# A new order of work on every engine in the second stage of a two-layer kernel

## What was changed

It changes the numbers that the pieces `yield`, and so the order of the pieces on each of the four engines in a round. The masking of the Gram matrix (`inverse` on VectorE) becomes a chain `masked` of lag 2 in place of 3: it runs in the round of its Gram matrix, which TensorE now computes at step 12. The first squaring waits for `p` alone, and the wait for `t0` moves to the first update. On GpSimd the first bias addition of the feed-forward comes after its rstd. No operation is added, removed or changed in size.

```diff
--- before.py
+++ after.py
@@ -1005,7 +1005,7 @@
         HA = Steps(sem("heads_act"), "sq ynT")
         HE = Steps(sem("heads_pe"), "ynT z")
         FD = Steps(sem("ffn_dve"), "stats mv xhat t2 x2")
-        FP = Steps(sem("ffn_pool"), "x1b ve rstd")
+        FP = Steps(sem("ffn_pool"), "ve rstd x1b")
         FA = Steps(sem("ffn_act"), "h2T")
         FE = Steps(sem("ffn_pe"), "h2T f")
         VD = Steps(sem("value_dve"), "stats mv xm h")
@@ -1031,7 +1031,7 @@
         CE = Steps(sem("slots_pe"), "count gb")
         block = ctx.enter_context(nc.Block())
         hbank, fbank, vbank, sqbank, upbank, ebank, wbank, rbank = m.bank
-        CHAINS = dict(heads=0, ffn=1, value=2, gram=2, inverse=3, train=4, route=5, pick=5, settle=6, send=6)
+        CHAINS = dict(heads=0, ffn=1, value=2, gram=2, masked=2, inverse=3, train=4, route=5, pick=5, settle=6, send=6)
 
         def at(stream, t):
             return stream[:, bass.ds(t, 1), :].rearrange("p a c -> p (a c)")
@@ -1113,11 +1113,11 @@
                         send_tile(u)
 
             def heads(t, slot, turn):
-                yield 3
+                yield 2
                 if t:
                     pool.wait_ge(*HD("x1", t - 1))
                 pool.tensor_tensor(xb[:, :], at(m.x, t), m.wob[:, :], ALU.add).then_inc(HP["xb"], 1)
-                yield 4
+                yield 3
                 pool.wait_ge(*HD("s2", t))
                 pool.tensor_tensor(vh[:, :], s2[:, :], m.head_eps[:, :], ALU.add).then_inc(HP["vh"], 1)
                 pool.wait_ge(*HP("vh", t))
@@ -1125,15 +1125,15 @@
 
             def ffn(t, slot, turn):
                 yield 0
+                pool.wait_ge(*FD("mv", t))
+                pool.tensor_tensor(ve[0][:, :], mv[0][:, 1:2], m.eps[:, :], ALU.add).then_inc(FP["ve"], 1)
+                pool.wait_ge(*FP("ve", t))
+                pool.tensor_tensor(rstd[0][:, :], ve[0][:, :], m.half[:, 0:1], ALU.pow).then_inc(FP["rstd"], 1)
+                yield 4
                 pool.wait_ge(*HD("x1", t))
                 if begun(t, 1):
                     pool.wait_ge(*FD("x2", t - 1))
                 pool.tensor_tensor(x1b[:, :], x1[slot][:, :], m.bf[:, :], ALU.add).then_inc(FP["x1b"], 1)
-                yield 2
-                pool.wait_ge(*FD("mv", t))
-                pool.tensor_tensor(ve[0][:, :], mv[0][:, 1:2], m.eps[:, :], ALU.add).then_inc(FP["ve"], 1)
-                pool.wait_ge(*FP("ve", t))
-                pool.tensor_tensor(rstd[0][:, :], ve[0][:, :], m.half[:, 0:1], ALU.pow).then_inc(FP["rstd"], 1)
 
             def value(t, slot, turn):
                 yield 1
@@ -1162,10 +1162,10 @@
         def _(dve):
             def heads(t, slot, turn):
                 y = at(m.y, t)
-                yield 3
+                yield 6
                 dve.wait_ge(*HA("sq", t))
                 dve.tensor_reduce(s2[:, :], heads_of(sq[:, :]), AX.X, ALU.add).then_inc(HD["s2"], 1)
-                yield 9
+                yield 8
                 dve.wait_ge(*HP("rh", t))
                 dve.scalar_tensor_tensor(heads_of(yn[:, :]), spread(rh[:, :], HEAD), HEAD ** 0.5, heads_of(y),
                                          ALU.mult, ALU.mult).then_inc(HD["yn"], 1)
@@ -1188,14 +1188,14 @@
                        .then_inc(steps["xm"], 1)
 
             def ffn(t, slot, turn):
-                yield 2
+                yield 0
                 dve.wait_ge(*HD("x1", t))
                 norm(FD, 0, x1[slot][:, :], None, t)
-                yield 5
+                yield 4
                 dve.wait_ge(*FP("rstd", t))
                 dve.tensor_scalar(xhat[:, :], x1[slot][:, :], mv[0][:, 0:1], rstd[0][:, 0:1], ALU.subtract, ALU.mult)\
                    .then_inc(FD["xhat"], 1)
-                yield 14
+                yield 11
                 dve.wait_ge(*FE("f", t))
                 dve.tensor_tensor(t2[:, :], fbank[:, CH:2 * CH], m.mod[0][:, 5, :], ALU.mult).then_inc(FD["t2"], 1)
                 dve.wait_ge(*FD("t2", t))
@@ -1206,14 +1206,14 @@
                 yield 1
                 dve.wait_ge(*FD("x2", t))
                 norm(VD, 1, x2[slot][:, :], m.mod[1][:, 1, :], t)
-                yield 6
+                yield 5
                 dve.wait_ge(*VP("rstd", t))
                 dve.wait_ge(*VD("xm", t))
                 dve.scalar_tensor_tensor(h3[slot][:, :], xm[1][:, :], rstd[1][:, 0:1], m.mod[1][:, 0, :], ALU.mult,
                                          ALU.add).then_inc(VD["h"], 1)
 
-            def inverse(t, slot, turn):
-                yield 0
+            def masked(t, slot, turn):
+                yield 12
                 dve.wait_ge(*ME("g", t))
                 dve.scalar_tensor_tensor(
                     p0[:, :, :], sqbank[:, 0:P].rearrange("p (one s) -> p one s", one=1).to_broadcast([P, 2, P]),
@@ -1222,10 +1222,10 @@
                 dve.tensor_tensor(inv[slot][:, :], p0[:, 1, :], m.ident[:, :], ALU.add).then_inc(MD["t0"], 1)
 
             def train(t, slot, turn):
-                yield 7
+                yield 3
                 dve.wait_ge(*BE("xw", t))
                 dve.tensor_tensor(diff[:, :], ebank[:, 0:CH], m.bv[:, :], ALU.subtract).then_inc(BD["diff"], 1)
-                yield 15
+                yield 10
                 dve.wait_ge(*BE("y", t))
                 dve.tensor_tensor(t3[:, :], ebank[:, CH:2 * CH], m.mod[1][:, 2, :], ALU.mult).then_inc(BD["t3"], 1)
                 dve.wait_ge(*BD("t3", t))
@@ -1235,10 +1235,10 @@
                 dve.tensor_tensor(x3[slot][:, :], t3[:, :], x2[slot][:, :], ALU.add).then_inc(BD["x3"], 1)
 
             def route(t, slot, turn):
-                yield 10
+                yield 7
                 dve.wait_ge(*BD("x3", t))
                 norm(RD, 2, x3[slot][:, :], m.mod[1][:, 4, :], t)
-                yield 13
+                yield 9
                 dve.wait_ge(*RP("rstd", t))
                 dve.wait_ge(*RD("xm", t))
                 dve.scalar_tensor_tensor(at(m.y, t), xm[2][:, :], rstd[2][:, 0:1], m.mod[1][:, 3, :], ALU.mult, ALU.add)\
@@ -1344,7 +1344,7 @@
             then(dve.tensor_copy(masks[:, 0, :], m.earlier[:, :]))
             then(dve.tensor_copy(masks[:, 1, :], m.later[:, :]))
 
-            unrolled_pipeline(in_order(heads, ffn, value, inverse, train, route, pick, settle), TILES, S)
+            unrolled_pipeline(in_order(heads, ffn, value, masked, train, route, pick, settle), TILES, S)
 
             def by_block(ap):
                 return ap.rearrange("p (e one) -> p e one", one=1).to_broadcast([P, E, B])
@@ -1398,16 +1398,16 @@
                 return bank[:, 0:CH].rearrange("p (k s) -> p k s", k=KH)
 
             def heads(t, slot, turn):
-                yield 0
+                yield 1
                 if t:
                     act.wait_ge(*HD("s2", t - 1))
                 act.activation(sq[:, :], at(m.y, t), ACT.Square).then_inc(HA["sq"], 1)
-                yield 8
+                yield 10
                 act.wait_ge(*HE("ynT", t))
                 act.activation(ynT[:, :, :], halves(hbank), ACT.Copy).then_inc(HA["ynT"], 1)
 
             def ffn(t, slot, turn):
-                yield 3
+                yield 5
                 act.wait_ge(*FE("h2T", t))
                 for k in range(KH):
                     for b in range(BATCH):
@@ -1428,7 +1428,7 @@
                     act.activation(inv[slot][:, :], upbank[:, 0:P], ACT.Copy).then_inc(MA[f"t{j}"], 1)
 
                 for j in range(1, 6):
-                    yield (0, 1, 2, 4, 6)[j - 1]
+                    yield (0, 2, 4, 6, 9)[j - 1]
                     act.wait_ge(*ME(f"sq{j}", t))
                     n = 2 if j < 5 else 1
                     act.activation(pw[j % 2][:, 0:n, :], sqbank[:, 0:n * P].rearrange("p (n s) -> p n s", n=n),
@@ -1483,28 +1483,28 @@
                 return last
 
             def heads(t, slot, turn):
-                yield 10
+                yield 11
                 pe.wait_ge(*HD("yn", t))
                 turned(hbank, yn).then_inc(HE["ynT"], 1)
-                yield 13
+                yield 15
                 pe.wait_ge(*HA("ynT", t))
                 project(hbank[:, CH:2 * CH], ynT, m.wo).then_inc(HE["z"], 1)
 
             def ffn(t, slot, turn):
-                yield 4
+                yield 3
                 pe.wait_ge(*FD("xhat", t))
                 turned(fbank, xhat).then_inc(FE["h2T"], 1)
-                yield 7
+                yield 9
                 pe.wait_ge(*FA("h2T", t))
                 project(fbank[:, CH:2 * CH], h2T, m.wf).then_inc(FE["f"], 1)
 
             def value(t, slot, turn):
-                yield 5
+                yield 6
                 pe.wait_ge(*VD("h", t))
                 turned(vbank, h3[slot]).then_inc(VE["h3T"], 1)
 
             def gram(t, slot, turn):
-                yield 16
+                yield 12
                 pe.wait_ge(*VA("h3T", t))
                 if begun(t, 1):
                     pe.wait_ge(*MA("pw5", t - 1))
@@ -1515,10 +1515,10 @@
 
```

(17 more changed lines are left out.)

## What the kernel has to compute

```python
yn = ((y - mean) * rsqrt(var + LN_EPS)).reshape(b, t, c)          # per head
x = x + ga * ((yn * ln_w + ln_b) @ W_o)                           # heads
h = layernorm(x) * (1 + cb) + sb
x = x + gb * (h @ (W + up @ lora).T + bias)                       # ffn
# the second layer, with modulations of its own
h = layernorm(x) * (1 + ca) + sa                                  # value
v = h @ Wkv[d:, :].T + bkv[d:]
def step(W, inp):                                                 # inverse, train
    xt, vt = inp
    y = xt @ W.T
    err = y - vt
    gW = 2.0 / (b * d) * (err.T @ xt)
    return (W - eta * gW, y)
x = x + ga * ys
h = layernorm(x) * (1 + cb) + sb                                  # route
logits = h @ Wg + bg                                              # then the experts
```

## Baseline

| | |
|---|---|
| time, median of 3 | 1554.15 us (1551.38 to 1554.81) |
| the profiled execution's own time | 1552.52 us |
| span of its profile | 1550.7 us |
| TensorE busy | 1300.7 us (84% of the span) |
| VectorE busy | 1035.3 us (67%) |
| ScalarE busy | 639.1 us (41%) |
| GpSimd busy | 746.9 us (48%) |
| 700 to 800 us (second stage): TensorE, VectorE, ScalarE, GpSimd busy | 83.65, 66.79, 44.62, 57.53 us |
| granted TensorE clock in that stretch | 0.98 |

### Its profile

How to read it: one execution, slowest core, us unless ns; L and a number is a source line. 1 busy time by engine, 2 the same in 40 slices (tenths; PEclk the granted TensorE clock), 3 DMA queues, 4 the chain that set the end, 5 groups by cost and what they waited for, 6 DMA issues and landing times. The chain is left out here.

```text
span 1550.7 us, 33368 instructions
## 1 busy us (share of the span) xinstructions
PE 1300.7 (84%) x12579; PEld 1160.3 (75%) x12579; DVE 1035.3 (67%) x2978; ACT 639.1 (41%) x1770; POOL 746.9 (48%) x1036
## 2 busy tenths in 40 slices
PE   3589999999998578878888888727999999999996
PEld 1467777777777357767777767517999999999996
DVE  3678888888888356676676666434666667667664
ACT  0034444444444234434444444214445545555452
POOL 0044444444444244445555545354565665665652
PEclk9599999999999589999999999857999999999998
DMA  7120000000000300000100000012334334333322
GB/s 150 32 79 2 2 3 2 2 3 2 3 3 2 86 4 18 21 18 21 22 14 22 21 18 22 18 39 65 70 79 97 75 76 99 76 80 83 66 44 25
DMA packets 77340, 60.59 MB, mean 39 GB/s; under 512 B 37338, under 2 KB 71678, under 8 KB 77182
## 3 DMA queue, kind: packets, MB, share of 16 engines
q1 hardware_dynamic: 57214, 37.33, 9.3%
q0 software_dynamic: 19968, 21.14, 8.3%
HBM read 38.44 MB, written 19.99 MB: 38 GB/s over the span
## 5 line engine op out<-in xcount | busy, mean ns | idle before, releaser
L1849 ACT ACTIVATE d_hid<-bank,expert_b 128x246 f32<-128x246 f32 x320 | 131.7, 463 | 215.8 <-PE bank L1880 211.4
L1718 POOL DMA_INDIRECT out<-d_res,d_who x80 | 130.0, 1625 | 159.0 <-DVE d_res L1806 133.9
L1880 PE MATMUL bank<-d_xg_upper,d_w_upper 128*128 128x246 f32 x640 | 180.6, 282 | 8.7 <-DVE d_xg_lower L1769 5.2
L1778 DVE TENSOR_TENSOR d_hid_lower<-d_hid,d_hid_upper 128x492 fp32r<-128x492 f32 x160 | 103.4, 674 | 126.4 <-ACT d_hid_upper L1841 126.4
L1898 PE MATMUL bank<-d_w_upper,d_hid_upper 128*123 128x256 f32 x640 | 183.0, 286 | 0.0
L1880 PE MATMUL bank<-d_xg_lower,d_w_upper 128*128 128x246 f32 x640 | 180.2, 282 | 0.0
L1898 PE MATMUL bank<-d_w_lower,d_hid_upper 128*123 128x256 f32 x640 | 179.9, 281 | 0.0
L1880 PE MATMUL bank<-d_xg_upper,d_w_lower 128*128 128x246 f32 x640 | 179.9, 281 | 0.0
L1898 PE MATMUL bank<-d_w_upper,d_hid_lower 128*123 128x256 f32 x640 | 179.3, 280 | 0.0
L582 POOL TENSOR_TENSOR a_xf<-a_xf,a_hT 128x256 f32<-128x256 f32 x128 | 86.5, 697 | 118.3 <-DVE a_xf L643 118.3
L599 POOL TENSOR_TENSOR a_kq<-a_kq,a_tot 128x128 f32<-128x128 f32 x192 | 89.1, 476 | 94.9 <-PE bank L841 94.3
(11 more groups left out here) (293 smaller groups left out, 3452.3 us busy)
## 6 DMA issues: line engine op xcount, KB each, us to landing
expert_w<-in_L_ffn_W SPq DMA_DIRECT2D x16, 1024.0 KB, 5.3
x_stream<-in_L_attn_query SPq DMA_DIRECT2D x64, 64.0 KB, 2.2
out<-b_x SPq DMA_DIRECT2D x64, 64.0 KB, 2.7
normed<-y_stream SPq DMA_DIRECT2D x64, 64.0 KB, 2.0
wmod<-in_L_wmod SPq DMA_DIRECT2D x2, 1536.0 KB, 8.0
d_who<-lists,get POOLq DMA_INDIRECT x80, 2.4
d_rows<-normed,d_who POOLq DMA_INDIRECT x80, 2.7
out<-d_res,d_who POOLq DMA_INDIRECT x80
```

Of the source, the lines that this page charges most:

```text
L1718: pool.indirect_dma_start(out=out[:, :], out_offset=bass.IndirectOffsetOnAxis(ap=token(n, i), axis=0), in_=res[n % 2][:, i, :], in_offset= ...
L1778: dve.tensor_tensor(hs[slot % 2][1][:, fs, :], hid[:, fs, :], hs[slot % 2][0][:, fs, :], ALU.subtract).then_inc(HD[f"lower{j}"], 1)
L1849: act.activation(hid[:, f, :], m.bank[1 + j][:, (f % 2) * GROUP:(f % 2 + 1) * GROUP], ACT.Gelu_apprx_tanh, bias=m.b1[s][:, f:f + 1]).then_ ...
L1880: last = pe.matmul(m.bank[1 + f // 2][:, (f % 2) * GROUP:(f % 2 + 1) * GROUP], w1[w][:, k, f * P:(f + 1) * P], xg[slot % 2][x][:, k * GROU ...
```

## Timing with the edit

New time over old: 0.9715, so faster.

The changed kernel takes 1511.86 us (median of four executions, 1508.79 to 1512.45), against 1554.48 us for the kernel before in the same comparison (1551.38 to 1559.02). The ratio is 0.9715, with a 95% interval of 0.9693 to 0.9738: 42.6 us less.

A forecast was written before the change was run, and what follows sets the result against it. It took the loop from output product through norm, xhat and transposition to bound the steady round: 5.4 plus 7.1 us, about 12.5 for 13.31. Over 32 rounds that saves 27 us, giving 1527 us, between 1507 and 1545.

The forecast's parts named there:

- Nothing runs at its limit, and TensorE's stops set the pace; they should go: Second stage's steady round: TensorE's waits for masked Gram matrix (0.9 us), error copy (0.55), transposed feed-forward input (0.38) get filled.
- What binds then is the loop over the output product, the residual, its norm, xhat and its transposition: Second stage: this loop, closed by the rest of TensorE's list, sets the round, about 12.5 us in place of 13.31.
- The part of the round behind xhat's transposition grows from 6.55 to 7.1 us: Transposition to next output product: six 128-column products add about 1.5 us; waits of 0.55 and 0.38 go.
- The part of the round up to the transposition falls from 6.76 to 5.4 us: Output product to transposition: masking (0.7 us), head sums (0.42), rstd wait (0.47) go, value error (0.42) comes; xhat no longer stretched.
- 32 rounds of 0.8 us, 27 us: Second stage: 32 tiles counted as 32 such rounds, each 0.8 us shorter, 27 us in all, hence 1527 us.
- No later stage takes it back: Stages after the second: none should take back the 27 us gained.
- The way to a slower end, GpSimd's queue making VectorE the longest loop: VectorE: rstd and bias addition queued ahead of route norm delay masking; 0.3 us more per round, 1564 us; slower: chance 0.10.

The follow-up runs named there:

- the kernel with xhat first: The changed kernel with the value error moved behind xhat on VectorE in place of ahead of it; 1502.09 us, ratio 0.9663 to the kernel before.

## Review

### Why the prediction was right in its direction and its loop, and too small

The main cause of the 42.6 us: a steady round of the second stage, from one output product of the first layer to the next, fell from 13.31 to 11.99 us, and 31 rounds of 1.32 us make 40.9. TensorE executes a fixed list and had stopped four times in each round, for the masked Gram matrix (0.90 us), the first copied power (0.47), the transposed feed-forward input (0.36) and the error copy (0.51). After the change it stops for xhat, the normalized feed-forward input (1.14), and for a copy of the inverse (0.24), and a weight load waits for a copied power (0.27). No work was taken away on any engine.

The prediction, point by point:

- *Nothing runs at its limit, and TensorE's stops set the pace; they should go.* Right, though it named three stops and left out the one for the first copied power (0.47 us). All four are gone from the steady rounds. Putting two of them back one at a time shows that they counted: with the error copy behind the other copies the kernel took 1552.82 us (the round 13.48 us), with the feed-forward product ahead of the state update 1527.61 us (12.67 us).
- *What binds then is the loop over the output product, the residual, its norm, xhat and its transposition.* Right. TensorE now waits 1.14 us for xhat in every steady round. With xhat taken one operation earlier on VectorE, at the same amount of work, the round was 11.82 us and the kernel took 1502.09 us.
- *The part of the round behind xhat's transposition grows from 6.55 to 7.1 us.* The number came out, 7.18 us, partly by luck. Six products moved in and two stops moved out, as forecast. But in dense work a 128-column product follows the one before in 0.22 us (at 761.91 and 762.13 us in the changed kernel's round), so that six cost about 1.3 us and not 1.5; the two stops were worth more than their recorded 0.36 and 0.51 us, about 1.4 together; and two new ones came that the sum left out, the 0.24 us for the inverse and the 0.27 us at a weight load, about 0.8 together (estimates, from the distances between starts of products).
- *The part of the round up to the transposition falls from 6.76 to 5.4 us.* This is the step that failed, by its size: it fell to 4.81. Two terms were too small. From VectorE's first operation on the output product to the start of xhat, 4.73 us became 3.30, 1.43 less, where the sum had 1.17; it counted 0.7 us for the masking, which took 0.94 with VectorE's 0.15 us wait for the Gram matrix. And from the start of xhat to its transposition 0.97 us became 0.45, where the sum gave 0.2 us: xhat itself fell from 0.81 to 0.40 us, and TensorE, idle now, takes it at once, where before it had other products in front.
- *32 rounds of 0.8 us, 27 us.* The number of rounds was nearly right (31); the 0.8 should have been 1.3. The product is also off by a little: 32 times 0.8 is 25.6.
- *No later stage takes it back.* Right: what follows the second stage's last masking of a Gram matrix took 562.7 us before and 562.1 after.
- *The way to a slower end, GpSimd's queue making VectorE the longest loop.* It didn't come. VectorE does wait 0.71 us for GpSimd's rstd ahead of the route norm's last operation. But it gets through the residual behind it in time, and still waits 0.43 us for TensorE's Gram matrix before the masking.

The prediction had read the round of before as a single loop through xhat. The runs show two chains of nearly the same length, which met at the transposition: TensorE's list with its stops, and the norm chain, whose xhat was ready at 764.54 us for a transposition at 764.70. With the norm chain alone shortened, xhat was ready 1.4 us early and the time was the same (1556.09 against 1556.08 us). With the Gram matrix alone moved, TensorE's 0.9 us wait went, 0.60 us of it returned as a wait for xhat, and the round fell by 0.35 us only (1536.49 us). The whole change shortened both chains at once, hence 1.32 us per round.

The stops also cost more than their recorded length. With the feed-forward product put back, its stop of 0.41 us lengthened the round by 0.68 us; with the error copy put back, its stop of 1.23 us did so by 1.49 us: about 0.26 us more each. The rows show what it is made of: in dense work a product's record of 0.39 us is overlapped by the next for 0.17 us, which a stop takes away, and the first product behind a stop has a record 0.10 us longer (1.13 us against 1.03). Counted from start to start of the products, the four stops of a round before cost about 3.4 us and those after about 2.2 (an estimate), 1.2 of the measured 1.32. The Trainium skill, in TensorE: Matmul & The Clock Gate, section Step-by-step: what each phase is for, says that in a stream the drain of one matmul overlaps the fill of the next, which an isolated matmul can't hide; the traces agree in kind, with 0.26 us more per stop here.

Open: what the error copy's and the feed-forward product's new places would give alone in the kernel before wasn't tried. Putting the state product back behind the second squaring, in the kernel with xhat first, cost 11.3 us. The steady rounds explain 3.5; in the rounds where TensorE doesn't wait for xhat the stop is paid in full; and two rounds ran at a lower granted clock, for which no run shows the reason.

### What to carry to other kernels

Where an engine executes a fixed list, follow one item around a steady round and split it where the chains meet: the time is the longest closed loop, not the sum of the waits. A stop ahead of the meeting point can hide behind the other chain (0.9 us removed gave 0.35), while a stop behind it was paid in full and about 0.26 us more. In the gap of a product that waits for a copy put one that needs nothing fresh, and on the copying engine put the copy first whose reader comes first.

### What the runs showed of the hardware that was not expected

**VectorE beside GpSimd.** A VectorE operation on two SBUF operands, or xhat's on one with two scalars, that started during a 256-wide addition of GpSimd took longer, and its length followed from the addition's end. The norms' last operation (0.47 us alone) ended 0.27 to 0.30 us behind the end of the addition in these traces, whether it took 0.94 us (after the change, at 756.63 beside the addition at 756.43) or 0.69, when it started later in the addition. This pair is from the kernel with xhat first and the state product put back:

```profile
759.82 0.72 POOL L1119 TENSOR_TENSOR b_xb<-x_stream,wob 128x256 f32<-128x256 f32 x1
...
760.14 0.69 DVE L1212 SCALAR_TENSOR_TENSOR b_h<-b_xm,b_rstd,mod 128x256 f32<-128x256 f32 x1
```

xhat took 0.81 us before, ending 0.15 us behind the addition, and 0.40 after. The new order moved the stretching from xhat, on the loop, to operations that have time: the value norm's last (0.47 to 0.94 us) and the heads' normalization (0.42 to 0.94). VectorE's busy time rose by 11.7 us, and the kernel is faster all the same. An operation that was running when GpSimd's began kept its length (xhat, 0.40 us, where the addition began 0.12 us behind it); the next one was stretched. The Trainium skill, in the GPSIMD Engine Reference, section 8. Key points, says that GpSimd shares its SBUF interfaces with VectorE and contends with instructions in a 2-port mode or with two SBUF inputs; the traces agree, with 0.94 against 0.47 us for two inputs.

**The granted clock in the middle of dense work.** In the kernel before, the granted clock dropped to 1.2 GHz (0.50 of full speed) for about 3 us in single rounds without a pick (in a pick, VectorE chooses the two best experts of several tiles at once). Three such rounds took 14.97 us in place of 13.31. One such stretch, with the clock behind the five busy times:

```profile
776.00:779.00 3.00, 3.00 (x12) 2.64 (x12) 1.74 (x4) 0.66 (x2) 2.65 (x5) 0.50 0.00 0
```

TensorE had just stopped 0.91 and 0.47 us, as in every round. After the change such rounds are gone, as they are with the Gram matrix alone moved. The stops alone don't explain them: with the error copy late TensorE stopped 1.13 and 1.23 us in every round of 13.48 us, and no such round came. Why they came is open. In the changed kernel's steady part the clock falls only with the picks, where TensorE stops 3.5 us for VectorE and then runs on at half the clock (the four passes of the state product 1.91 us in place of 1.03):

```profile
677.65 0.48 PE L1591 MATMUL bank<-c_oh,c_ahead 128*128 128x128 f32 x1 [3.54 <-DVE c_oh L1278]
...
680.59 1.91 PE L1482 MATMUL bank<-w0t,b_h3T 128*128 128x256 f32 x4
```

The two about balance: the single slow rounds are gone, and the rounds with a pick became longer. What the 31 intervals between the maskings of neighbouring tiles hold beyond 31 steady rounds is 434.5 - 412.6 = 21.9 us before (31 times 13.31) and 394.0 - 371.7 = 22.3 us after (31 times 11.99). A round with a pick takes 18.4 to 19.2 us after, 6.4 to 7.3 more than a steady one. Before, a pick lengthened two rounds, to 16.28 and about 14.9 us, 4.6 more than two steady ones. The longest single rounds of the stage are now the three with a pick, with about 20 us in all beyond steady ones.
